# First-round levels of two graph attentions transposed from repeated columns, one stage earlier

### What does this kernel compute?

```python
h = gat_conv(x, edge_index, W1, a_src1, a_dst1, b1, HEADS, HID, True)     # 4 heads of 256
h = relu(layer_norm(h, g1, be1)) + (x @ Wr1 + br1)
h1 = h
h = gat_conv(h, edge_index, W2, a_src2, a_dst2, b2, 1, OUT_DIM, False)    # 1 head of 768
h = layer_norm(h, g2, be2) + (h1 @ Wr2 + br2)                             # h1 @ Wr2 + ...: the "skip"
# gat_conv: e = leaky_relu(alpha_src[src] + alpha_dst[dst], 0.2); softmax of e over the edges of each dst;
#           out[dst] += xl[src] * alpha
```

### Which lines change?

The levels of each first round are made at the end of the stage before. TensorE transposes one column of levels, read 128 times over (a broadcast access), once for each destination block of the round: four blocks in the first attention, two in the second, for each of the two levels. ScalarE's copy of the second level's row from PSUM to SBUF also moves into the earlier stage, and so does the transposition of all the levels (for the rows in memory). The memset of ones, the diagonal product on VectorE and the multiplication by ones go away. In the second layer's skip, the shift is added before the PSUM sum and not after it, and the wait for the landing of the last skip store moves from the end of its stage into the next stage's SyncE program, ahead of the loads that read it. Buffers are allocated earlier where the new order of writing asks for it.

```diff
 # prepare, VectorE: both writes of level now signal level_ready
 # prepare, ScalarE, at its end
+            act.wait_ge(first_spread, 1)
+            act.activation(first_row, first_level[1], ACT.Copy)
 # prepare, TensorE, at its end
+            pe.wait_ge(level_ready, 2)
+            for k in (1, 0):
+                for c in range(first_wide):
+                    last = pe.transpose(first_level[k][:, c * P:(c + 1) * P],
+                                        level[:, k, 0, c:c + 1].broadcast_to([P, P]), ident[:, :])
+                last.then_inc(first_spread, 1)
+            pe.transpose(ps_l[0:LEVELS, :], level[:, :, :, :].rearrange("p k h b -> p (k h b)"), ident[:, :]
+                         ).then_inc(level_turned, 1)
...
 # attend_and_project, at its start
-            pool.memset(ones, 1.0).then_inc(ones_set, 1)
...
             def score(n):
-                if n == 0:
-                    dve.wait_ge(first_level_ready, 1)
-                    dve.wait_ge(spread, 2)
-                elif r and s == 0:
+                if r and s == 0:
                     dve.wait_ge(level_in[r % 2], 32 * ((r + 1) // 2))
...
-            dve.tensor_tensor(diagonal, ident[:, :].unsqueeze(1).unsqueeze(1).broadcast_to([P, 2, WIDE, P]),
-                              level_cols[:, :, 0, 0:WIDE].unsqueeze(3).broadcast_to([P, 2, WIDE, P]), ALU.mult
-                              ).then_inc(diagonal_ready, 1)
...
-            act.wait_ge(spread, 1)
-            act.activation(level[0][:, 1, :], first_level[1], ACT.Copy).then_inc(first_level_ready, 1)
             exponential(0)
-            act.wait_ge(level_turned, 1)
-            act.activation(level_T, ps_l[0:LEVELS, 0:P], ACT.Copy).then_inc(level_moved, 1)
+            act.activation(level_T, ps_l, ACT.Copy).then_inc(level_moved, 1)
...
-            pe.wait_ge(ones_set, 1)
-            pe.wait_ge(diagonal_ready, 1)
-            for k in (1, 0):
-                pe.matmul(first_level[k], ones, diagonal[:, k, :, :].rearrange("p b c -> p (b c)"), start=True, stop=True
-                          ).then_inc(spread, 1)
-            pe.transpose(ps_l[0:LEVELS, 0:P], level_cols[:, :, :, :].rearrange("p k h b -> p (k h b)"), ident[:, :]
-                         ).then_inc(level_turned, 1)
...
 # attend_and_project, the skip
-            sp.wait_ge(skip_out, 16 * NB)
...
+            def add_shift(b):
+                if b == 0:
+                    dve.wait_ge(row_ready, 1)
+                dve.wait_ge(res_in[b % 2], 16 * (b // 2 + 1))
+                dve.tensor_tensor(out[b % 2][:, :], out[b % 2][:, :], shift_row[:, :], ALU.add).then_inc(shift_added, 1)
+
             def close_skip(b):
                 dve.wait_ge(skipped, b + 1)
-                dve.wait_ge(res_in[b % 2], 16 * (b // 2 + 1))
-                if b == 0:
-                    dve.wait_ge(row_ready, 1)
-                dve.tensor_tensor(out[b % 2][:, :], ps_s[:, 0:F2], out[b % 2][:, :], ALU.add).then_inc(summed, 1)
-                dve.wait_ge(summed, b + 1)
-                dve.tensor_tensor(out[b % 2][:, :], out[b % 2][:, :], shift_row[:, :], ALU.add).then_inc(skip_ready, 1)
+                dve.wait_ge(shift_added, b + 1)
+                dve.tensor_tensor(out[b % 2][:, :], ps_s[:, 0:F2], out[b % 2][:, :], ALU.add).then_inc(skip_ready, 1)
...
                 if b:
+                    add_shift(b - 1)
                     close_skip(b - 1)
...
                 scores(b)
                 if b == NB - 1:
+                    add_shift(b)
                     mask(NB - 1)
...
 # attend_and_project, TensorE: the next block's skip product waits
-                    pe.wait_ge(summed, b)
+                    pe.wait_ge(skip_ready, b)
...
 # attend_and_project, at its end: ScalarE's copy, and on TensorE
+            pe.wait_ge(level_ready, 2)
+            for k in (1, 0):
+                for c in (0, 1):
+                    last = pe.transpose(first_level_2[k][:, c * P:(c + 1) * P],
+                                        level_cols_2[:, k, c:c + 1].broadcast_to([P, P]), ident[:, :])
+                last.then_inc(first_spread, 1)
+            pe.transpose(ps_l_2, level_cols_2[:, :, :].rearrange("p k b -> p (k b)"), ident[:, :]).then_inc(level_turned, 1)
...
 # attend_and_turn: the same removals as at the start of attend_and_project, and on SyncE
         for i, r in enumerate((bias, gain)):
             sp.dma_start(rows[:, i, :], r.partition_broadcast(P)).then_inc(rows_in, 16)
+
+        sp.wait_ge(skip_stored, 16 * NB)
         for b in (0, 1):
             load_skip(b)
```

More of the change, by code:

```diff
@@ L197, in prepare @@
 def prepare(nc, x, src, dst, dst_groups, counts, w, w_parts, w_raw, w_skip, skips, skips_raw, a_src, a_dst, b_skip, skip,
-            xl_rows, src_col, level, places, table, ident, ones, eps_half, slopes):
+            xl_rows, src_col, level, places, first_row, table, ident, ones, eps_half, slopes):
     F = HC
@@ L243, in prepare @@
         turn = [banks[:, 0:NPAD], banks[:, 3 * BANK:3 * BANK + NPAD]]
+        first_level, ps_l = [banks[:, i * BANK:(i + 1) * BANK] for i in (4, 5)], banks[:, 6 * BANK:6 * BANK + P]
+        first_wide, LEVELS = BANK // P, 2 * HEADS * NB
         (src_in, dst_in, grouped_in, att_in, bias_in, consts, cleared, looped, order, lanes_ready, diag_ready,
@@ L253, in prepare @@
          term_ready, terms_done, scores_ready, product_free, skipped, skip_ready, absent_ready, masked, low_turned,
-         reduced) = (
+         reduced, level_ready, first_spread, level_turned) = (
             sem(n + "_p") for n in (
@@ L257, in prepare @@
                 "xT_moved", "product", "term_ready", "terms_done", "scores_ready", "product_free", "skipped",
-                "skip_ready", "absent_ready", "masked", "low_turned", "reduced"))
+                "skip_ready", "absent_ready", "masked", "low_turned", "reduced", "level_ready", "first_spread",
+                "level_turned"))
         x_in = [sem(f"x_in_p{u}") for u in (0, 1)]
@@ L591, in _ @@
             link(dve.scalar_tensor_tensor(out=score, in0=score, scalar=SLOPE, in1=score, op0=ALU.mult, op1=ALU.max))
-            dve.tensor_tensor(level[:, 0, :, :], to, score, ALU.subtract)
+            dve.tensor_tensor(level[:, 0, :, :], to, score, ALU.subtract).then_inc(level_ready, 1)
             dve.scalar_tensor_tensor(out=level[:, 1, :, :], in0=to, scalar=SLOPE, in1=score, op0=ALU.mult,
-                                     op1=ALU.subtract)
+                                     op1=ALU.subtract).then_inc(level_ready, 1)
         @block.scalar
@@ L775, in _, with attend_and_project @@
                 last.then_inc(low_turned, 1)
[L776 to L781, removed]
+            pe.wait_ge(level_ready, 2)
[6 more added lines that the diff above has]
+                         ).then_inc(level_turned, 1)
+    return xl_0, first_level[0], ps_l[0:LEVELS, :]
+def attend_and_project(nc, table, table_2, table_in, weights, w2, xl_rows, prepared, src_col, levels, bias, gain, shift,
+                       skip, w_skip, a_src, a_dst, b_skip, shift_2, residual, counts, skip_2, skip_out, xl_2, src_col_2,
+                       level_cols_2, first_row_2, sum_columns, ident, eps_half, slopes, places):
     WIDE, F, F2, AHEAD = 4, HC, C_IN, 2
@@ L791, in attend_and_project @@
     rounds = [(w, head) for w in range(len(windows)) for head in range(HEADS)]
-    ROUNDS, UNITS, LEVELS = len(rounds), len(rounds) * NB, 2 * HEADS * NB
+    ROUNDS, UNITS = len(rounds), len(rounds) * NB
     WEIGHTS, PART = len(places["weight"]), F // 2
@@ L812, in attend_and_project @@
     MASKS_LAST = range(6, NB - 1)
+    xl_0, first_level, ps_l = prepared
     with ExitStack() as ctx:
@@ L822, in attend_and_project @@
         dst_col_2 = sb("dst_col2", [P, NB, 1], FP32)
-        ones, diagonal, level_T = (h[:, NB - 1 - i, 0:n] for i, n in enumerate((P, 2 * WIDE * P, P)))
-        diagonal, level_T = diagonal.rearrange("p (k b c) -> p k b c", k=2, b=WIDE), level_T[0:LEVELS, :]
+        level_T = h[0:ps_l.shape[0], NB - 1, 0:P]
         inverse = sb("inverse_m", [P, ROUNDS, WIDE], FP32)
@@ L833, in attend_and_project @@
         ps_t, ps_w, ps_s = (banks[:, i * BANK:(i + 2) * BANK] for i in (2, 6, 0))
-        turn, ps_l = banks[:, 2 * BANK:2 * BANK + NPAD], banks[:, 6 * BANK:7 * BANK]
-        first_level = [banks[:, i * BANK:(i + 1) * BANK] for i in (4, 5)]
+        turn = banks[:, 2 * BANK:2 * BANK + NPAD]
+        first_level_2, ps_l_2 = [banks[:, i * BANK:i * BANK + 2 * P] for i in (4, 5)], banks[0:2 * NB, 6 * BANK:6 * BANK + P]
         (rows_in, scored, exp_ready, weight_ready, used, order_total, inverse_ready, taken, biased, counted, averaged,
@@ L841, in attend_and_project @@
         (far_ready, att_in, skip_high, skip_split, turned, high_moved, xT_moved, product, terms_done, cols_ready,
-         high_kept, product_free, skipped, skip_ready, skip_out, absent_ready, masked, low_turned, order,
```

(69 more changed lines are left out.)

### What does the profiler show before the change?

The page is one execution under the profiler, slowest core; times in us unless marked ns, Lnnn a source line. Parts: engine busy times, 40 slices in busy tenths (PEclk is TensorE's granted clock), DMA queues, the critical chain, the costliest instruction groups (busy, mean ns, idle before and its releaser), DMA issues. The chain is left out here.

```text
span 1251.9 us, 17603 instructions
## 1 busy us (share of the span) xinstructions
PE 1155.6 (92%) x6530; PEld 979.1 (78%) x6530; DVE 861.8 (69%) x1795; ACT 498.2 (40%) x911; POOL 185.9 (15%) x259
## 2 busy tenths in 40 slices
PE   2799999995999999999997999699999999999897
PEld 1466667763888888888885888589888988898797
DVE  7988887997899988676666699735543553355243
ACT  4778884231564464011133355423332242224110
POOL 4644442200000000000001132220120020003000
PEclk9799999997999999999997999989999999999899
DMA  7111111232641114212245122220020012003243
GB/s 246 44 64 47 59 66 47 88 149 90 214 136 59 51 46 139 80 64 79 82 135 205 34 76 77 73 92 1 17 98 5 5 47 68 1 14 106 63 156 123
DMA packets 52210, 101.58 MB, mean 81 GB/s; under 512 B 6472, under 2 KB 27052, under 8 KB 52126
## 3 DMA queue, kind: packets, MB, share of 16 engines
q1 hardware_dynamic: 47278, 95.37, 22.6%
q10 hardware_dynamic: 4608, 4.98, 1.1%
q0 software_dynamic: 240, 0.12, 0.1%
HBM read 70.88 MB, written 29.57 MB: 80 GB/s over the span
## 5 line engine op out<-in xcount | busy, mean ns | idle before, releaser
L1129 PE MATMUL banks_m<-xl,weight_m 128*128 128x257 f32 x800 | 177.1, 383 | 3.0 <-DVE weight_m L1008 3.0
L1129 PEld LDWEIGHTS banks_m<-xl,weight_m 128*128 128x128 f32 x800 | 152.2, 191 | 28.4 <-DVE weight_m L1008 6.6
L1728 PE MATMUL banks_x<-xl,part_high 128*128 128x512 f32 (+1 forms) x400 | 101.9, 347 | 4.9 <-DVE part_low L1533 4.9
L1049 ACT ACTIVATE weight_m<-weight_m,src_col 128x512 f32<-128x512 f32 (+1 forms) x120 | 77.0, 650 | 73.6 <-DVE weight_m L999 73.4
L741 PE MATMUL banks<-skips_high,xT 128*128 128x512 f32 x240 | 88.1, 416 | 0.0
L741 PE MATMUL banks<-weight_high,xT 128*128 128x512 f32 x240 | 87.4, 418 | 0.0
L1301 PE MATMUL banks_m<-skips_m,xT_m 128*128 128x512 f32 (+1 forms) x480 | 85.1, 336 | 0.0
L435 DVE TENSOR_SCALAR key_hot<-key_ids,key 128x360 bf16<-128x360 f16 x316 | 83.1, 324 | 0.3 <-DVE key L535 0.3
L1728 PEld LDWEIGHTS banks_x<-xl,part_high 128*128 128x128 f32 x400 | 70.6, 194 | 15.0 <-DVE part_low L1533 5.8
L1301 PEld LDWEIGHTS banks_m<-skips_m,xT_m 128*128 128x128 f32 x480 | 74.4, 190 | 9.4
L1301 PE MATMUL banks_m<-weight_high,xT_m 128*128 128x512 f32 (+1 forms) x320 | 81.0, 340 | 0.0
(11 more groups left out here) (298 smaller groups left out, 2522.9 us busy)
## 6 DMA issues: line engine op xcount, KB each, us to landing
xl_rows<-xl_t SPq DMA_DIRECT2D x10, 514.0 KB, 3.5
xl<-xl_rows SPq DMA_DIRECT2D x4, 1285.0 KB, 7.6
skip<-out_p SPq DMA_DIRECT2D x10, 512.0 KB, 2.9
skip_t_m<-skip SPq DMA_DIRECT2D x10, 512.0 KB, 3.3
w_raw<-in_L_ffn_Wqk SPq DMA_DIRECT2D x6, 768.0 KB, 5.9
xt<-in_x SPq DMA_DIRECT2D x10, 384.0 KB, 3.9
out_m<-in_x SPq DMA_DIRECT2D x10, 384.0 KB, 3.0
skip<-out_m SPq DMA_DIRECT2D x10, 384.0 KB, 2.3
```

The lines of the kernel that those rows point to most:

```text
L1049: act.activation(weight[n % WEIGHTS][:, 0:wide], weight[n % WEIGHTS][:, 0:wide], ACT.Exp, bias=src_col[:, s, head, 1:2]).then_inc(exp_read ...
L1129: last = pe.matmul(sums[r % 2][:, k, 0:HID + 1], weight[n % WEIGHTS][:, k * P:(k + 1) * P], xl[:, head, s, :] if r else xl_0[:, s, :], sta ...
L1728: last = pe.matmul(sums[r % 2][:, k, bank, 0:columns], of[:, k * P:(k + 1) * P], to[:, s, at:at + columns], start=(s == 0 and i == 0), sto ...
```

### How long did it take before?

| what | value |
|---|---|
| time, median of 3 runs | 1255.96 us (1254.57 to 1256.03) |
| profiled execution: time, span | 1253.69 us, 1251.9 us |
| TensorE (PE) busy | 1155.6 us, 92% |
| VectorE (DVE) busy | 861.8 us, 69% |
| ScalarE (ACT) busy | 498.2 us, 40% |
| GpSimd (POOL) busy | 185.9 us, 15% |
| mean granted TensorE clock | 0.971 of full speed |

### Did it help?

The kernel now needs 0.66% less time.

The changed kernel takes 1246.08 us (median of 6 runs, 1243.35 to 1249.41) where the kernel before takes 1255.51 us (6 runs, 1254.30 to 1256.19): ratio 0.9934, 95% interval 0.9921 to 0.9947, which is 8.3 us less (6.7 to 9.9); between the two medians it is 9.4 us. The forecast was 1248.2 us. Gains in the whole time are worked out from such ratios, unless said otherwise.

A forecast was written before the change was run, and what follows sets the result against it. No engine at its limit at the stage starts: attention waits for a chain from levels to first score. Savings of 3.4 and 4.5 us, together 7.9, take 1255.96 to about 1248; predicted 1248.2 us, between 1245.0 and 1252.0.

The forecast's parts named there:

- Everything behind a stage start moves with it: At both stage starts: whatever starts earlier moves everything behind it, because TensorE, busy 92% of the span, follows directly.
- a later stage would give some back by waiting for weights: Later stages: some of the 7.9 us saved may be lost waiting for weights from memory; no size given.
- First boundary, 3.4 us (3.0 to 3.9): Levels' end to first attention's first score: nine transposes, hand-over, then score at once at 300.5 to 301.4, not 304.42 us.
- the hand-over 1.83: Between stages: the passage to the next stage takes 1.83 us, read at the first boundary and assumed at both.
- Second boundary, 4.5 us: Start of the second attention: 1.5 us from an earlier stage start plus 3.0 us from the score following at once.
- the start of the next stage at about 668.4 us: Second boundary: without the landing wait, the stage starts 1.83 us after the store's issue ended, not at 669.89 us.
- The early addition changes nothing at the stage's end: Before the second boundary: TensorE gets the last mask 0.96 us late, VectorE has one addition less after; its end stays.
- Store's landing: Second boundary: landing is part of the 3.25 us from issue end to next stage; not waiting leaves a 1.83 us hand-over.
- A score at once after the start, 3.0 us: Second boundary: the first score follows the stage start at once and not 3.0 us later.
- The rival, 8.6 us lost to TensorE waiting for nine early additions: Skip: VectorE reaches early additions late, TensorE waits up to 0.96 us in nine blocks; about 1257 us; no separate chance.

### Why the prediction came out right

The main cause: two waits at stage boundaries became shorter. From the levels to the first score of the first attention it was 7.08 us and is 3.78, and from the last scores of that stage to the first score of the second attention 14.69 and 9.38. Together that is 8.6 us by the profiles, where 7.9 were forecast and 8.3 (6.7 to 9.9) measured. Over half of it is the replacement of a diagonal product and a multiplication by ones with short transposes (3.3 us at the first boundary, 1.2 at the second, and 0.95 more there that hang on TensorE's clock). The store's landing that is no longer waited for gave 2.0 us, the earlier place 0.9, the order of the additions 0.3.

The misses below, 0.5 us and 0.3 us, both point to a larger gain. The forecast and the median are 2.1 us apart and the runs of the changed kernel 6 us, so it is the terms, read from traces, that bear the forecast out, and not the closeness of the sum.

- **Everything behind a stage start moves with it.** Held. From the first score of the first attention to the last scores of its stage the profiles show 353.79 us before and 354.29 after, from the first score of the second attention to the end 579.0 and 579.7. In the eight kernels profiled the two stretches spread over 0.7 and 1.8 us. That a later stage would give some back by waiting for weights does not show beyond that.
- **First boundary, 3.4 us (3.0 to 3.9).** Held: 3.30 us with TensorE's clock down, and 3.99 (7.08 to 3.09) in a kernel with this boundary changed alone, whose transposes ran with the clock up. That kernel was 3.9 us (2.3 to 5.6) faster than before. The forecast's terms, added again, give 300.4 and not 300.5 us for the early end, a saving of up to 4.0 us. Its terms were each a little long: nine transposes at the lower clock 2.2 us for 2.05 measured, the hand-over 1.83 for 1.67. The method carries all of it: with the same transposes issued at the start of the next stage, the wait was 3.69 us (clock down) or 2.91 (clock up). Early, nine transposes stand ahead of the hand-over; late, only those that the score needs stand behind it.
- **Second boundary, 4.5 us.** The mechanism held, the size was off: 5.3 us. The step that missed is the start of the next stage at about 668.4 us, from a hand-over of 1.83 us counted from the end of the store's issue. The profile has the next stage 1.53 us after the issue began, 1.21 after it ended and 1.55 after VectorE's last addition. So the hand-over was counted from too late a point, and 1.83 us is not its price everywhere: 1.83 was read at the first boundary of the kernel before, with VectorE last (1.79 to the first instruction of the stage); at the same boundary with VectorE last again, but transposes at the start of the next stage in place of the products, the first instruction came after 1.58 us. What makes the difference is open.
- **The early addition changes nothing at the stage's end.** Missed by 0.3 us. The forecast had TensorE 0.96 us late and VectorE relieved of as much. With the old order put back alone, the last store came 8.11 us after the last scores and not 7.80. The early addition took up an empty stretch of VectorE, so that the last mask, and TensorE behind it, came 0.69 us later and not 0.96.
- **Store's landing.** With the wait for it put back alone, the next stage began 3.50 us after the store's issue and not 1.53, so it was worth 1.97 us; the profile has SyncE waiting 2.0 us for the landing there. The Trainium skill, page "DMA: Bandwidth & Descriptors", section "Anatomy of one DMA — SWDGE (gpsimd) path", puts about 2.0 us of fixed time on a DMA of that path, most of it the confirmation of the write. That is a figure for another path: this store goes by a hardware queue, with 2.3 us from issue to landing in the profile of before, and no run here times the same store on the path of that page.
- **A score at once after the start, 3.0 us.** Held: it begins 0.05 us after the stage's first instruction. The runs divide this further. With the skip part alone (early addition, moved wait) the stretch from the last scores to the first score fell by 3.2 us: 1.97 of wait, 0.3 of addition, and 0.95 because TensorE's clock was still up for the multiplication, in that execution at least. Transposes in its place, at the start of the stage, took 1.2 us more off, and the earlier place 0.9, since they then run beside VectorE's last addition. The five of them took 0.7 us there, as forecast.
- **The rival, 8.6 us lost to TensorE waiting for nine early additions**, did not occur: with the additions in their old order that stage took 353.8 us from its first score to its last scores, in the changed kernel 354.3; in all five kernels with the early addition 353.7 to 354.3, in the three without it 353.8 to 354.4. Its premise was misread too: it had PSUM freed only after both additions in any case, but in the kernel before TensorE waited for the first of the two alone (`summed`).

What the profiled execution lost, 2.6 us ahead of the first levels, is not shown to come from the change. 1.4 us of it were there already when TensorE began the stage's last forty transposes (287.81 for 286.38 us), and of the eight kernels profiled one other shows that, whose first stage is that of before. The other 1.2 us are those transposes at a lower clock: from the first of them to the levels' end it took 12.1 to 12.3 us in six kernels, two of them with the first stage of before, and 11.0 us in the kernel before and one more. Why these executions differ is open.

### What carries over to other kernels?

At a stage start, list the chain to the first instruction of the work that sets the end, and shorten its parts before moving them: here eight short transposes of repeated columns did what a product over 1024 columns and two multiplications over 512 columns did, and four did it at the second boundary for half as many columns. Moving a link ahead of the hand-over pays only where another engine is busy anyhow, as at the second boundary (0.9 us) and not at the first (0.1 to 0.2 us the other way). A stage needs to wait for the landing of its last store only where somebody reads it or writes over the buffer that it reads; here that wait alone was 2 us.

### What did the runs show of the hardware?

TensorE's clock made the price of the same instructions vary. Twenty transposes, always 5.9 us behind the start of the same first set, took these times in four kernels, of which the first and third have the same first stage:

```profile
292.25 2.68 PE L774 MATMUL banks<-ident,lowest_p 128*128 128x128 f32 x20 [1.35 <-DVE cols_p L586]
```

```profile
293.69 3.88 PE L780 MATMUL banks<-ident,lowest_p 128*128 128x128 f32 x20 [1.35 <-DVE cols_p L590]
```

```profile
292.11 3.79 PE L774 MATMUL banks<-ident,lowest_p 128*128 128x128 f32 x20 [1.35 <-DVE cols_p L586]
```

```profile
292.40 4.01 PE L780 MATMUL banks<-ident,lowest_p 128*128 128x128 f32 x20 [2.04 <-DVE cols_p L590]
```

They are, in order, the kernel before, the kernel after, the kernel before with only the early addition and the moved wait, and the kernel before with only the first boundary changed. In each TensorE had stood idle for 7.1 us ahead of the first set, and the clock had gone from 2.4 to 1.2 GHz (1.00 to 0.50 granted). In the first it was back before the second set, in the second and third during it. In the fourth it was back during the first set (1.00 from 290 to 292 us), fell again during the second (0.73 from 292 to 294, 0.50 from 294 to 296) and came back at its end (0.92 from 296 to 298); that set took longest. The Trainium skill, page "TensorE: Matmul & The Clock Gate", section "What's actually happening", calls the number of slow matmuls variable from run to run; these traces agree.

And an idle stretch has two prices: what it lasts, and what the clock takes after it. At the second boundary the multiplication by ones took 1.10 us where it came after 3.46 us of idle TensorE with the clock still up, and 2.05 us where it came after 6.43 us with the clock down. The length alone did not decide: in the second case the clock was down 2.5 us after TensorE had stopped, and with the wait for the landing put back in the changed kernel it was still up after 3.9 us (663.13 to 667 us).
